# An LSTM cell and its input product in half-precision parts

**Profile.** One profiled execution on the slowest core, in us unless ns is written; L12 is line 12 of the kernel. 1 busy time (PEld: TensorE's weight loads), 2 busy tenths in 40 slices (PEclk: granted clock), 3 DMA queues, 4 the chain that ended last, 5 costly groups with the idle time before them and its releaser, 6 DMA issues.

```text
span 2691.3 us, 79647 instructions
## 1 busy us (share of the span) xinstructions
PE 2454.4 (91%) x29990; PEld 1917.9 (71%) x29991; DVE 1691.7 (63%) x8081; ACT 1124.9 (42%) x3464; POOL 428.0 (16%) x487
## 2 busy tenths in 40 slices
PE   6999999999999999997999999799997998899987
PEld 5777777777777777776999999555575433388476
DVE  4666666666666666665555555566664598852565
ACT  2223333333333333223666666211353666543654
POOL 1001000000000000000111111133353000000444
PEclk9999999999999999999999999899997899999989
DMA  9925545211221211303777777421355442100124
GB/s 310 351 93 179 183 167 206 73 58 62 65 73 59 68 58 66 117 7 122 265 248 254 256 254 247 152 95 64 97 155 160 145 133 87 43 0 0 34 82 139
DMA packets 180680, 351.54 MB, mean 131 GB/s; under 512 B 34760, under 2 KB 108312, under 8 KB 168600
## 3 DMA queue, kind: packets, MB, share of 16 engines
q1 hardware_dynamic: 157944, 293.64, 33.0%
q0 software_dynamic: 20512, 51.93, 5.8%
q10 hardware_dynamic: 1920, 1.84, 0.2%
HBM read 194.97 MB, written 152.38 MB: 129 GB/s over the span
## 4 chain that ended last, share of the span: by engine, by line
PE 73%; DVE 15%; ACT 6%; issue 4%; DMA 2%; POOL 0%; SPq 0%; POOLq 0%; DVEq 0%; ACTq 0%
PE bank L2012 19%; PE bank L2187 8%; PE bank L2198 8%; PE bank L1999 7%; PE bank L2297 4%; DVE rhpart L1370 3%; PE bank L2569 3%; ACT bank L888 2%; PE bank L2351 2%; PE bank L2306 2%; PE bank L2365 2%; PE bank L2659 2%; DVE h_high L1385 2%; PE bank L2463 2%; PE bank L2446 2%
## 5 line engine op out<-in xcount | busy, mean ns | idle before, releaser
L2012 PE MATMUL bank<-h_high,WB 128*128 128x8 f16 x9216 | 417.5, 169 | 31.0 <-DVE h_high L1385 23.7
L2012 PEld LDWEIGHTS bank<-h_high,WB 128*128 128x128 f16 x9216 | 340.9, 105 | 115.8 <-DVE h_high L1385 94.0
L2012 PE MATMUL bank<-rhpart,WB 128*128 128x8 f16 x6144 | 285.6, 171 | 77.3 <-DVE rhpart L1370 10.4
L2012 PEld LDWEIGHTS bank<-rhpart,WB 128*128 128x128 f16 x6144 | 242.2, 106 | 120.7 <-DVE rhpart L1370 120.5
L2012 PE MATMUL bank<-h_low,WB 128*128 128x8 f16 x4608 | 297.0, 170 | 0.0
L1999 PE MATMUL bank<-XT,WB 128*128 128x128 f32 x768 | 295.4, 482 | 0.0
L2187 PE MATMUL bank<-WA,WB 128*128 128x256 f16 x1872 | 257.4, 274 | 2.6 <-DMA b_up<-b_cols 2.6
L2198 PE MATMUL bank<-WB,hid 128*128 128x256 f16 x1872 | 255.3, 273 | 0.0
L888 ACT ACTIVATE bank<-bank 128x16 f32<-128x16 f32 x512 | 86.0, 168 | 402.2 <-PE bank L2012 402.2
L1488 DVE SCALAR_TENSOR_TENSOR hid<-WA,hid 128x256 f16<-128x256 f32 x312 | 132.1, 424 | 188.3 <-ACT hid L941 188.3
L1385 DVE TENSOR_TENSOR_SCAN h_high<-mix_times,bank 128x32 f16<-128x32 f32 x512 | 113.0, 221 | 199.4 <-ACT bank L894 199.4
(11 more groups left out here) (389 smaller groups left out, 4462.8 us busy)
## 6 DMA issues: line engine op xcount, KB each, us to landing
WB<-w_parts SPq DMA_DIRECT2D x80, 1024.0 KB, 5.3
tile_rows<-WA SPq DMA_DIRECT2D x32, 2176.0 KB, 12.5
WA<-tile_rows SPq DMA_DIRECT2D x78, 272.0 KB
WB<-in_L_ffn_w SPq DMA_DIRECT2D x36, 512.0 KB, 5.0
w_parts<-WB SPq DMA_DIRECT2D x36, 512.0 KB, 3.3
GB<-gates SPq DMA_DIRECT2D x7, 2048.0 KB
WA<-expert_rows SPq DMA_DIRECT2D x16, 512.0 KB, 5.3
WA<-in_L_ffn_b SPq DMA_DIRECT2D x40, 128.0 KB, 5.5
```

Source lines behind the costliest of these rows:

```text
L2012: last = nc.tensor.matmul(bank[:, m * width + s * B:m * width + (s + 1) * B], wpart[:, g, w, k, m * P:(m + 1) * P], part[a][:, k * B:(k + ...
```

**Timings so far.**

| | us |
|---|---|
| median of 3 runs | 2691.25 |
| lowest to highest | 2690.36 to 2691.27 |
| profiled execution | 2693.06 |
| its span | 2691.3 |
| PE busy | 2454.4 (91%) |
| DVE busy | 1691.7 (63%) |
| ACT busy | 1124.9 (42%) |
| mean granted TensorE clock | 0.974 |

**Task.**

```python
# L2_cond, end: y has 64 states, projected to 256 features
# L2_ffn: x is that output (8 steps, 512 rows, 256)
c0 = jnp.broadcast_to(in_c, (batch, in_c.shape[0]))
def step(c, xt):
    ft = jax.nn.sigmoid(xt @ wf.T + c @ uf.T + bf)
    it = jax.nn.sigmoid(xt @ wi.T + c @ ui.T + bi)
    gt = jnp.tanh(xt @ wc.T + c @ uc.T + bc)
    c = ft * c + it * gt
    return (c, None)
c_final, _ = lax.scan(step, c0, x)
h = jnp.tanh(jnp.einsum('tbi,oi->tbo', x, wo) + c_final @ uo.T + bo)
```

**Change tried.** The recurrent weights of the three gates and the cell (times a scale) are split into a high and a low half-precision part, and the recurrent product becomes three half-precision products (`PARTS`). For the input product the states' high part lies on partitions 0 to 63 and the low part on 64 to 127, `Wo` is laid out twice, so the folded weights have 128 equal halves of rows, and two half-precision products with the weights' high and low part give all four combinations. The bias row of the folded weights becomes a bias column of its own (`gb_in`). The weights are split ahead: the recurrent ones after the first block's recurrence, the folded ones just before the stage. The cell is split each half: ScalarE writes the high part, VectorE the low one. The output product of the LSTM stays as it was. Buffers are moved to make room.

```diff
@@ -217,8 +217,15 @@
         ssm_y1 = WA[0:NS + 1, 0:4096]
         ssm_b = ssm_y1[0:NS]
-        woT = hidf[:, 1024:1024 + KD * (NS + 1)].rearrange("p (k n) -> p k n", k=KD)
-        wz = GB[0:NS + 1, 7168:8192].rearrange("p (g m) -> p g m", g=4)
+        woT = hidf[:, 1024:1024 + KD * (2 * NS + 1)].rearrange("p (k n) -> p k n", k=KD)
+        c2_pair = hidf[:, 1024:2048].bitcast(F16).rearrange("p (n k c) -> p n k c", n=2, k=KD)
+        c0_pair = sb("c0_pair", [P, 2, KD], F16)
+        u_part = HT[:, 0, 0:1536].bitcast(F16).rearrange("p (g n c) -> p g n c", g=3, n=2)
+        u_pair = WA[:, 6144:7680].bitcast(F16).rearrange("p (g n k m) -> p g n k m", g=3, n=2, k=KD)
+        y_pair = HT[:, 0, 0:2048].bitcast(F16)
+        wz_pair = GB[:, 7168:7936].bitcast(F16).rearrange("p (g n m) -> p g n m", g=3, n=2)
+        gb_in = sb("gb_in", [P, 3, KD])
+        wz3 = GB[0:NS + 1, 7936:8192]
         small_all = sb("small2", [P, 12])
...
@@ -587,7 +595,10 @@
                 load_tile(i, i, False)
             sp.wait_ge(uT_ready, 8)
-            sp.dma_start(u_dram, u_turned).then_inc(uraw_loaded, 16)
+            sp.dma_start(u_dram[:, 0:4], u_turned[:, 0:4]).then_inc(uraw_loaded, 16)
+            sp.dma_start(u_dram[:, 7:8], u_turned[:, 7:8]).then_inc(uraw_loaded, 16)
+            sp.wait_ge(rest_ready, RH_REST + 3)
+            sp.dma_start(u_dram[:, 4:7], HT[:, 0, 0:1536].rearrange("p (g c) -> p g c", g=3)).then_inc(uraw_loaded, 16)
             with sp.Fori(1, NET // 2) as n2:
...
@@ -922,6 +933,9 @@
             act.wait_ge(cent_ready, 1)
             nc.scalar.activation(cent_n[:, 1:2], cent_n[:, 0:1], ACT.Sqrt).then_inc(router_act, 1)
+            act.wait_ge(uT_ready, 8)
+            for g in range(3):
+                nc.scalar.mul(u_part[:, g, 0], u_turned[:, 4 + g], WSCALE).then_inc(wx_scaled, 1)
 
...
@@ -1116,7 +1130,10 @@
                     for g in range(4):
                         act.wait_ge(wz_psum, g + 1)
-                        nc.scalar.copy(wz[:, g], banks[g][0:NS + 1, 0:D]).then_inc(wz_ready, 1)
+                        if g < 3:
+                            nc.scalar.mul(wz_pair[:, g, 0], banks[g][:, 0:D], WSCALE).then_inc(wz_ready, 1)
+                        else:
+                            nc.scalar.copy(wz3, banks[g][0:NS + 1, 0:D]).then_inc(wz_ready, 1)
                 act.wait_ge(ssm_taken[0], (h + 1) * HB * 2)
...
@@ -1125,20 +1142,31 @@
             act.sem_inc(gate2_ready, 6)
             act.wait_ge(d3_psum, 2)
+            half = lambda g: 0.5 if g < 2 else 1.0
             for g in range(3):
                 for m in range(KD):
-                    first = nc.scalar.activation(gb0[:, g, m:m + 1], banks[6][:, g * KD + m:g * KD + m + 1], ACT.Identity,
-                                                 scale=0.5 if g < 2 else 1.0, bias=gb2[:, g, m:m + 1])
+                    i = 8 + g * KD + m
+                    first = nc.scalar.activation(gb_in[:, g, m:m + 1], banks[6][:, i:i + 1], ACT.Identity, scale=half(g), bias=gb2[:, g, m:m + 1])
+            link(first)
+            for g in range(3):
+                for m in range(KD):
+                    i = g * KD + m
+                    first = nc.scalar.activation(gb0[:, g, m:m + 1], banks[6][:, i:i + 1], ACT.Identity,
+                                                 scale=half(g) / ASCALE, bias=gb_in[:, g, m:m + 1])
             link(first)
             for j in range(B):
-                b = gb2 if j else gb0
+                b = gb_in if j else gb0
                 for h in range(2):
                     for g in range(3):
                         act.wait_ge(gate2_psum, j * 6 + h * 3 + g + 1)
                         for m in range(KD):
                             i = nc.scalar.activation(lstm[:, h, g, m], banks[h * 3 + g][:, m * 256:(m + 1) * 256], ACT.Tanh,
-                                                     scale=0.5 if g < 2 else 1.0, bias=b[:, g, m:m + 1])
+                                                     scale=half(g) / ASCALE, bias=b[:, g, m:m + 1])
                         i.then_inc(gate2_ready, 1)
+                    n = j * 2 + h
+                    if j + 1 < B:
+                        act.wait_ge(cell_ready, 2 + n + 1)
+                        nc.scalar.mul(c2_pair[:, 0, :, h * 256:(h + 1) * 256], c2[:, :, h * 256:(h + 1) * 256], XSCALE).then_inc(wide_high, 1)
             for m in range(KD):
...
@@ -1460,6 +1488,10 @@
                 V.tensor_copy(rw[:, 2, k, 0:2 * E], banks[7][:, k * 2 * E:(k + 1) * 2 * E])
             link(V.tensor_copy(rcb[:], banks[7][:, 64:64 + B * E].rearrange("p (b e) -> p b e", e=E)))
+            for g in range(3):
+                dve.wait_ge(wx_scaled, 3 + g + 1)
+                V.scalar_tensor_tensor(u_part[:, g, 1], u_turned[:, 4 + g], WSCALE, u_part[:, g, 0], ALU.mult, ALU.subtract
+                                       ).then_inc(rest_ready, 1)
             S = ffn[0]
...
@@ -1807,8 +1839,9 @@
 
             dve.wait_ge(uT_psum, 9)
-            V.tensor_copy(woT[:, :, 0:NS], banks[7][:, 0:KD * NS].rearrange("p (k n) -> p k n", k=KD))
-            V.tensor_copy(woT[:, :, NS:NS + 1], bo2[:].rearrange("p (k n) -> p k n", n=1)).then_inc(uT_ready, 1)
+            for i in range(2):
+                V.tensor_copy(woT[:, :, i * NS:(i + 1) * NS], banks[7][:, 0:KD * NS].rearrange("p (k n) -> p k n", k=KD))
+            V.tensor_copy(woT[:, :, 2 * NS:2 * NS + 1], bo2[:].rearrange("p (k n) -> p k n", n=1)).then_inc(uT_ready, 1)
             dve.wait_ge(w3_loaded, 3 * 16)
...
@@ -1816,6 +1849,8 @@
                 V.tensor_scalar(wr3b[:, k], ones[:], wr3[:, k:k + 1], None, ALU.mult).then_inc(d3_in, 1)
             link(V.tensor_scalar(gb2[:, 0:2], gb2[:, 0:2], 0.5, None, ALU.mult))
+            link(V.tensor_scalar(c0_pair[:, 0], cinit[:], 2.0 * XSCALE, None, ALU.mult))
+            V.scalar_tensor_tensor(c0_pair[:, 1], cinit[:], 2.0 * XSCALE, c0_pair[:, 0], ALU.mult, ALU.subtract)
             link(V.memset(c2, 2.0))
...
@@ -1838,7 +1873,14 @@
                 link(V.tensor_tensor(ssm_b[:, c], ssm_b[:, c], ssm_u[:, c], ALU.mult))
                 link(V.tensor_tensor_scan(ssm[:, c], decay, ssm_b[:, c], 0.0, ALU.mult, ALU.add))
-                V.tensor_tensor(ssm_b[:, c], ssm[:, c], ssm_c[:, c], ALU.mult).then_inc(ssm_y, 1)
+                link(V.tensor_tensor(ssm_b[:, c], ssm[:, c], ssm_c[:, c], ALU.mult))
+
+            def input_parts(j):
+
+                c = slice(j * TILE, (j + 1) * TILE)
+                link(V.tensor_scalar(y_pair[0:NS, c], ssm_b[:, c], XSCALE, None, ALU.mult))
+                V.scalar_tensor_tensor(y_pair[NS:2 * NS, c], ssm_b[:, c], XSCALE, y_pair[0:NS, c], ALU.mult, ALU.subtract
+                                       ).then_inc(ssm_y, 1)
 
...
@@ -1851,6 +1893,18 @@
                     state_space(j - HB - 1)
             state_space(HB - 1)
+            for g in range(3):
+                dve.wait_ge(wz_ready, g + 1)
+                V.scalar_tensor_tensor(wz_pair[:, g, 1], banks[g][:, 0:D], WSCALE, wz_pair[:, g, 0], ALU.mult, ALU.subtract
+                                       ).then_inc(wide_ready, 1)
+            for j in range(2):
+                input_parts(j)
+
+            def cell_low(n, c2h, h):
+                dve.wait_ge(wide_high, NTILE + n + 1)
+                V.scalar_tensor_tensor(c2_pair[:, 1, :, h * 256:(h + 1) * 256], c2h, XSCALE, c2_pair[:, 0, :, h * 256:(h + 1) * 256],
+                                       ALU.mult, ALU.subtract).then_inc(wide_ready, 1)
+
             for j in range(B):
...
@@ -1863,6 +1917,12 @@
                     if n < HB:
                         state_space(HB + n)
+                    if n >= HB and h == 0 and j + 1 < B:
+                        input_parts(j + 1)
+                    if j + 1 < B:
+                        cell_low(n, c2h, h)
+                    if n == 2:
+                        input_parts(2)
             dve.wait_ge(cpart_ready, 2)
...
@@ -2529,22 +2589,34 @@
             for g in range(4):
                 for k in range(KD):
-                    last = nc.tensor.matmul(banks[g][0:NS + 1, 0:D], woT[:, k], uT[:, g, k], start=k == 0, stop=k == KD - 1)
+                    rows, o = (slice(0, 2 * NS), banks[g][:, 0:D]) if g < 3 else (slice(NS, 2 * NS + 1), banks[g][0:NS + 1, 0:D])
+                    last = nc.tensor.matmul(o, woT[:, k, rows], uT[:, g, k], start=k == 0, stop=k == KD - 1)
                 last.then_inc(wz_psum, 1)
             pe.wait_ge(ssm_taken[0], 2 * B)
             pe.wait_ge(ssm_taken[1], B)
             pe.wait_ge(cell_ready, 2)
             for g in range(3):
                 for m in range(KD):
+                    i = g * KD + m
                     for k in range(KD):
-                        last = nc.tensor.matmul(banks[6][:, g * KD + m:g * KD + m + 1], uT[:, g + 4, k, half_of(m)], c2[:, k, 0:1],
-                                                start=(g, m, k) == (0, 0, 0), stop=k == KD - 1, skip_group_check=True)
```

(35 more changed lines are left out.)

**After the run.** Faster: a run takes 0.99% less time than it did.

The changed kernel takes 2664.72 us (median of 4 runs, 2664.09 to 2664.99) against 2691.26 us before: 26.5 us less, a ratio of 0.9901 with a 95% interval of 0.9884 to 0.9919. The prediction of 2664 us, range 2656 to 2676, holds it.

A forecast was written before the change was run, and what follows sets the result against it. The prediction took TensorE to bound the LSTM stage of the kernel before. A gain of 35 us less 4, 3 and 1 left 27 us, giving a forecast of 2664 us, range 2656 to 2676 us.

The forecast's parts named there:

- 35 us gained: LSTM stage: each half takes 5.24 us, 2.53 us less than 7.77 us, or 35 us over fourteen halves.
- 4 us lost in the first two tiles: First four cells: VectorE needs 6.0 us a half, more than 5.24; with input parts made there, about 4 us lost.
- 3 us for a later start: First half of the LSTM stage: starts about 3 us later, through six more bias columns and the first state space.
- 1 us for work ahead of the stage and rounding: Ahead of the LSTM stage: weight splits lie in the shadow of transfers but for some 0.5 us; 1 us subtracted.
- The prediction's 27 us: Whole kernel: the net gain left from 35 us less 4, 3 and 1.
- The feared other side: LSTM stage: cell chain exposed every half, clock 1.2 GHz, 10.5 us a half, kernel near 2729 us; chance of slower 0.03.
- the prediction's sum was 4.2 us: After a half's last recurrent product: two tanh, three VectorE operations, the cell's split and remainder take some 4.2 us.

**Why the prediction was right.**

The main cause: TensorE sets the pace of the LSTM stage, and a full-precision product of 256 columns occupies it for 0.432 us where a half-precision one takes 0.109 us. A half of a tile had 18 of the former, 7.77 us, and has 48 of the latter, 5.24 us. The stage, from the first of the products that fold `Wo` into the gates' weights to the end of the last recurrent product, fell from 127.5 to 100.8 us, 26.7 us, and the kernel from 2691.26 to 2664.72 us, 26.5 us. That the products themselves are the price, and not their data or a chain beside them, is shown by three changes of their number. With the recurrent product alone in half precision a half took 6.52 us (6 x 0.432 + 36 x 0.109 = 6.5) and the kernel 2675.71 us. With the input product alone it was 6.49 us (12 x 0.109 + 12 x 0.432 = 6.5) and 2680.38 us. With a fourth half-precision recurrent product added to the change it was 6.55 us (60 x 0.109) and 2680.66 us.

The prediction took 0.109 us from the rate of the expert stage, six products of the same shape every 0.655 us, and this held to the hundredth of a microsecond. The Trainium skill, "TensorE: Matmul & The Clock Gate", section "Back-to-back issue gap", gives columns / 2.4 + 2.5 ns at the full clock for what it calls the isolated gap between products, an estimate of 109.2 ns for 256 columns: the trace agrees with its 0.109 us. The section also says that this formula does not hold for a stream of products with a weight load each, which is what runs here, and gives 131 ns for 512 columns in such a stream. There the trace differs: at 2201 us of the changed kernel such a stream issues six products of 512 columns in 1.30 us, 0.216 us each, and the measurement decides. The Trainium skill's "FP8 and Floating Point Precision", section "TensorE Precision Notes", says that true full precision goes through the array in four passes; the trace agrees, 0.432 / 0.109 = 4.0. So three half-precision products in place of one full one save a quarter of the time, and two in place of one save half.

The two for the input are what the stacking buys. The full-precision input product had 65 rows and the recurrent one 128, and both took 0.432 us: the rows beyond 65 cost nothing. High and low part of 64 states on 128 rows therefore are one product, and 1.28 us a half comes from there, as much as the 1.25 us from the recurrent product, which has twice the work.

The prediction added its forecast up from four terms. Term by term against the traces:

- 35 us gained, fourteen halves of 5.24 us for 7.77 us: right in kind, 0.9 us too much. Between the first and the last recurrent product lie thirteen input products, the first tile's being made while ScalarE is still at work. 14 x 1.25 + 13 x 1.28 = 34.1 us.
- 4 us lost in the first two tiles, put down to VectorE alone, which needs 6.0 us a half for state space, cell and low part, and to the input parts made there: measured 4.4 us, but the step was incomplete, since it left out the clock, and that its size came out is partly luck. VectorE's pace was as forecast (5.93 us a half). From the first recurrent product to the end the changed kernel took 78.0 us, 5.9 us above 14 x 3.93 + 13 x 1.31 = 72.1 us. It is 1.5 us of low clock in the first recurrent product (5.41 us for 3.93), a wait of 3.0 us for the third tile's input parts (the high and low half-precision part of its states, made by VectorE), and 1.4 us of low clock in the input product behind that wait (2.73 us for 1.31, at a granted clock of 0.50, its products 0.21 us apart). The kernel before had the first of these too, 1.5 us (6.65 for 5.18), so 4.4 us are new. With those parts made ahead of the loop, where VectorE stands idle, the wait and the slow products behind it were gone and the stage took 98.5 us instead of 100.8. The state space ahead of the cell's low part then shows as waits of half a microsecond.
- 3 us for a later start, by six more bias columns on ScalarE and the first state space ahead of the first low part of the cell: measured 3.05 us from the start of the stage to the first recurrent product (22.81 us against 19.76 us). ScalarE's six more bias columns bring 1.1 us (the first tanh starts 14.4 instead of 13.3 us into the stage), and the first recurrent product starts 4.1 us after its cell instead of 2.1 us, since state space and low part come between; before, slow input products took the 2.1 us. Two further kernels bear this out: with the input product put back in full precision, and so without the six bias columns, the first recurrent product starts 1.2 us earlier, and with the recurrent product put back, so that nothing stands between the cell and TensorE, 4.0 us earlier.
- 1 us for work ahead of the stage and rounding: it did not appear. Outside the stage the execution after took 1.4 us less than that before, and the rest varied by 4.2 us among six profiled executions, so a half microsecond there cannot be seen.

34.1 - 4.4 - 3.05 = 26.65 us, against 26.7 us measured in the stage. The prediction's 27 us came this close because its errors cancelled: 0.9 us of gain too much and 0.4 us of loss too little against 1 us of cost that did not appear. The interval of the ratio, some 5 us either way, could not have told such differences.

The feared other side, a cell chain exposed in every half with the clock at 1.2 GHz, did not come. After the last recurrent product of a half TensorE has 60 products, 6.5 us, of other work, and the chain needs 4.3 us of it, from the end of the product at 2425.16 us to the end of the cell's low part at 2429.47 us (4.7 us in the halves in which VectorE makes input parts as well; the prediction's sum was 4.2 us):

```profile
2425.20 0.84 ACT L1163 ACTIVATE GB<-bank,gb_in 128x256 f32<-128x256 f32 x2 [0.23 <-PE bank L2642]
...
2428.78 0.69 DVE L1905 SCALAR_TENSOR_TENSOR hid<-hid 128x512 f16<-128x512 f32 x1 [0.70 <-ACT hid L1169]
```

The granted clock was 1.00 from the third recurrent product, at 2394.97 us, to the end of the stage. The windows of the kernel after (PE, PEld, DVE, ACT, POOL busy us with counts, then the granted clock, the DMA share and GB/s):

```profile
2378.61:2394.97 16.36, 13.37 (x97) 10.73 (x98) 15.45 (x23) 6.70 (x15) 0.00 (x0) 0.81 0.00 1
2394.97:2456.61 61.64, 61.63 (x565) 54.94 (x562) 36.80 (x57) 33.43 (x80) 0.00 (x0) 1.00 0.00 0
```

In the first line VectorE is busy for 15.45 of 16.36 us: for these two halves it, and not TensorE, sets the pace. In the second TensorE is busy throughout and VectorE for 60%.

**What to carry to other kernels.**

Where TensorE sets the pace, price a change of precision by the number of products and their columns, in the rate that another stage of the same kernel shows, and do not count rows (65 cost here what 128 did): operands with 64 rows or fewer can carry their high and low part in one product. Then look at what the split puts between producer and consumer. In a recurrence it lengthens the chain of every step (here to 4.3 us, hidden under 6.5 us of other products), and any unrelated work that stands in the same engine's queue ahead of the split, harmless before, now holds TensorE up, and the wait may cost clock as well: here 3.0 us of it cost another 1.4 us, while 1.7 us of it, with the fourth recurrent product added, cost next to none. Such work goes where that engine is idle.

**What was not expected of the hardware.**

Whether a short idle time costs the clock differs from kernel to kernel. Between the last recurrent product and the eight output products TensorE stands for 2.96 to 2.98 us in each kernel, waiting for the same tanh and cell. The same eight products of 512 columns then took 3.71 us at a granted clock of 1.00 (with the fourth recurrent product), 5.41 us at 0.68 (before and after), and 6.69 us at 0.55 (only the input product in half precision). The windows of these eight products, columns as above, in the kernel with only the input product in half precision:

```profile
2473.69:2480.38 6.69, 6.67 (x8) 2.52 (x8) 0.00 (x0) 0.69 (x1) 0.00 (x0) 0.55 0.00 0
```

and in the kernel with the fourth recurrent product:

```profile
2477.43:2481.14 3.71, 3.69 (x8) 1.43 (x8) 0.00 (x0) 0.69 (x1) 0.00 (x0) 1.00 0.00 0
```

So up to 3 us of a difference between two kernels can come from this alone, behind a gap that neither changed. The first recurrent product varied in the same way: the same 36 products took 5.41 us in the changed kernel, 6.24 us with the third input parts earlier and 6.84 us with only the recurrent product in half precision. In the profiled executions before and after the change both places lost the same (1.5 us in the first recurrent product, 5.41 us for the output products), so they cancel in the difference; no step of the prediction had that in it. With terms of 3 and 4 us in a sum, that is the accuracy to be had. What in each kernel decides it was not tried.
